# Set-up of the second attention layer: order of the first looks, three-part head copy, expert loads in the loop, row copies on another queue, six extra matmuls

**Profile.** One profiled execution on the slowest core, in us unless ns is written; L12 is line 12 of the kernel. 1 busy time (PEld: TensorE's weight loads), 2 busy tenths in 40 slices (PEclk: granted clock), 3 DMA queues, 4 the chain that ended last, 5 costly groups with the idle time before them and its releaser, 6 DMA issues. The chain is left out here.

```text
span 574.4 us, 7614 instructions; the slowest of 8 cores (564.0 to 574.4 us)
## 1 busy us (share of the span) xinstructions
PE 510.4 (89%) x2872; PEld 283.9 (49%) x2872; DVE 345.4 (60%) x566; ACT 266.1 (46%) x373; POOL 266.1 (46%) x162
## 2 busy tenths in 40 slices
PE   3865999999999999999999898977888777999998
PEld 2643444444444444444444433355664455555697
DVE  3645787686777766767577757246663676560321
ACT  2521454444534454454554434446453733345743
POOL 0400677967697669667776845032551201123000
PEclk9865999999999999999999988989997977799999
DMA  7201001100100101001001001042001959220000
GB/s 201 82 2 37 2 1 38 39 15 25 38 1 3 37 2 39 1 2 39 0 2 39 1 3 37 1 143 93 1 1 40 249 66 214 40 49 1 1 1 10
DMA packets 13192, 22.93 MB, mean 40 GB/s; under 512 B 5091, under 2 KB 8228, under 8 KB 13028
## 3 DMA queue, kind: packets, MB, share of 16 engines
q1 hardware_dynamic: 13156, 22.44, 15.6%
HBM read 17.44 MB, written 0.26 MB: 31 GB/s over the span
## 5 line engine op out<-in xcount | busy, mean ns | idle before, releaser
L572 POOL TENSOR_TENSOR psum_k<-psum_k,prob 128x1024 f32<-128x1024 f32 x90 | 215.7, 2396 | 107.9 <-DVE psum_k L728 76.9
L700 DVE TENSOR_REDUCE mx<-look 128x2 f32<-128x1024 f32 x128 | 156.6, 1224 | 90.2 <-PE look L859 90.1
L614 ACT ACTIVATE prob<-lane 128x1024 f32<-128x1024 f32 x128 | 124.7, 1022 | 159.3 <-PE lane L882 103.3
L902 PE MATMUL pv<-prob,c_all 128*64 128x512 f32 x512 | 125.3, 611 | 0.0
L859 PE MATMUL look<-k_lead,q_lead 64*128 64x512 f32 x256 | 66.0, 511 | 18.0 <-DVE mx L700 17.7
L859 PEld LDWEIGHTS look<-k_lead,q_lead 64*128 64x128 f32 x256 | 25.1, 193 | 87.5 <-DVE mx L700 61.9
L902 PEld LDWEIGHTS pv<-prob,c_all 128*64 128x64 f32 x512 | 31.4, 137 | 63.1 <-issue 50.4
L882 PE MATMUL lane<-q_lead,step_lead 64*128 64x512 f32 x256 | 51.9, 398 | 0.6 <-ACT prob L614 0.6
L882 PE MATMUL lane<-q_lead,step_rest 64*128 64x512 f32 x256 | 51.4, 393 | 0.0
L882 PE MATMUL lane<-q_rest,step_lead 64*128 64x512 f32 x256 | 51.4, 391 | 0.0
L1863 POOL TENSOR_SCALAR_AFFINE_SELECT prob<-prob 128x176 f32<-128x176 f32 (+2 forms) x32 | 13.9, 434 | 64.8 <-ACT prob L1829 64.8
(11 more groups left out here) (309 smaller groups left out, 706.1 us busy)
## 6 DMA issues: line engine op xcount, KB each, us to landing
w_all<-in_experts SPq DMA_DIRECT2D x9, 512.0 KB, 6.1
rb<-scratch_sums SPq DMA_DIRECT2D x16, 256.0 KB
kk<-k_head SPq DMA_DIRECT2D x4, 512.0 KB, 6.6
whole<-in_experts SPq DMA_DIRECT2D x3, 512.0 KB, 3.7
kk<-kr SPq DMA_DIRECT2D x1, 1536.0 KB, 9.7
cs<-in_cs SPq DMA_DIRECT2D x1, 1024.0 KB, 7.3
hidden<-in_hidden SPq DMA_DIRECT2D x1, 768.0 KB, 8.9
fkb<-in_fkb SPq DMA_DIRECT2D x1, 520.0 KB, 8.8
```

The costliest lines, as they stand in the source:

```text
L572: nc.gpsimd.tensor_tensor(total, total, prob[kt][:, :, :], ALU.add).then_inc(summed, 1)
L614: nc.scalar.activation(prob[kt][:, :, :], lane[kt % 2][:, :, :], ACT.Exp, scale=D0 ** -0.5).then_inc(exp_done, 1)
L700: nc.vector.reduce_max(mx[g % 2][:, x % 2, :, x // 2], look[:, :, :], AX.X).then_inc(look_read, 1)
L902: ins = nc.tensor.matmul(pv[D0 * h:D0 * (h + 1), :], m.c_all[:, kt, :], prob[kt][:, h, :], start=(kt == 0), stop=(kt == NT - 1))
```

**Timings so far.**

| stretch of core 0, us | what runs there | PE busy, us | DVE busy, us | ACT busy, us | granted clock | DMA, GB/s |
|---|---|---|---|---|---|---|
| 440 to 450 | latents, rotary parts, six expert loads | 9.23 | 5.80 | 3.83 | 1.00 | 258 |
| 455 to 459 | ScalarE's rotary copies, first head copy under way | 0.90 | 1.00 | 4.00 | 1.00 | 127 |
| 459 to 464 | first four looks | 4.51 | 3.36 | 2.76 | 0.66 | 86 |
| 464 to 469 | third quad's heads | 3.71 | 3.20 | 2.73 | 1.00 | 0 |
| 469 to 473 | last two looks of quad 0, first maximum | 2.07 | 3.18 | 0.33 | 0.73 | 125 |
| 473 to 477 | three looks of quad 1 | 2.88 | 3.72 | 0.00 | 0.50 | 151 |
| 477 to 482 | loop, quad 0 | 4.91 | 3.37 | 3.00 | 0.59 | 225 |
| 482 to 487 | loop, quad 0 | 3.23 | 1.53 | 1.37 | 1.00 | 205 |
| 487 to 492 | loop, quad 0 | 5.00 | 3.23 | 1.19 | 0.59 | 88 |
| 492 to 497 | loop, fourth quad's heads | 4.74 | 0.71 | 1.65 | 0.72 | 0 |
| 522 to 527 | loop, quad 3 | 4.93 | 0.43 | 4.11 | 1.00 | 3 |

**Reference program.**

```python
x = x + L0_attn(layernorm(x)); x = x + L0_ffn(layernorm(x))      # x: (2, 1024, 128)

# L1_attn: 16 heads of 8, and 32 rotary values that all heads share
c_kv = x @ W_kv_down                                   # x is the layernorm of the stream
k_rope = _rotary_apply(c_kv @ W_k_rope, cos, sin)
k = (c_kv @ W_k_up).reshape(Bb, Tt, NH, HD)
v = (c_kv @ W_v_up).reshape(Bb, Tt, NH, HD)
q = (x @ W_q).reshape(Bb, Tt, NH, HD)
q_rope = _rotary_apply(x @ W_q_rope, cos, sin)
scores = jnp.einsum('bqhd,bkhd->bhqk', q, k)
scores = scores + jnp.einsum('bqr,bkr->bqk', q_rope, k_rope)[:, None]
scores = scores / math.sqrt(HD + D_R)
scores = jnp.where(causal[None, None], -jnp.inf, scores)
w = jax.nn.softmax(scores, axis=-1)
attn = jnp.einsum('bhqk,bkhd->bqhd', w, v).reshape(Bb, Tt, D_MODEL)
x = x + attn @ W_o

# L1_ffn: eight experts and a shared one, 128 -> 512 -> 128, two chosen per token
x = x + L1_ffn(layernorm(x), ...)
```

**Change tried.**

- The six expert loads ahead of the second layer's list and the three behind `m` items become nine loads inside the loop, each after the exponential of units 0, 2 and 6 of quads 0, 1 and 2.
- `m`'s row copy is issued by ScalarE instead of SyncE. SyncE's copy of the rotary part for the third slot keeps its place in the list but no longer stands behind the row copy.
- `START1` puts all six looks of quad 0 and `m` ahead of the third quad's `K` and `Q`.
- The first quad's head copy: the keys' copy of 512 KB becomes four copies, heads 0 and 1, then `Q`, then heads 2 and 3; the first look waits for the former, the third look for the rest.
- In quad 3, score units 2 to 7 get a 128x512 matmul whose result is overwritten. The first look has five such clock-keeping matmuls in place of four.
- ScalarE's exponential table is loaded two items earlier. In the first layer a semaphore is merged with another.

```diff
@@ -444,9 +444,8 @@
         st_filled, exp_done, pv_done, ut_ready = sem("st_filled"), sem("exp_done"), sem("pv_done"), sem("ut_ready")
         summed, first_summed, last_summed, norm_done = sem("summed"), sem("first_summed"), sem("last_summed"), sem("norm_done")
         stepped, step_led, step_split = sem("stepped"), sem("step_led"), sem("step_split")
-        shift_filled, shift_read, value_filled, value_read, bias_filled = (sem("shift_filled"), sem("shift_read"),
-                                                                           sem("value_filled"), sem("value_read"),
-                                                                           sem("bias_filled"))
+        shift_filled, shift_read, value_filled, value_read = (sem("shift_filled"), sem("shift_read"),
+                                                              sem("value_filled"), sem("value_read"))
         piece_in, piece_led, piece_split = sem("piece_in"), sem("piece_led"), sem("piece_split")
         turned = whole[:, 0:BLK]
         normal = turned.rearrange("p (t e) -> p t e", e=P)
@@ -667,7 +666,7 @@
                                    ).then_inc(value_read, 1)
                 elif kind == "B":
 
-                    act.wait_ge(bias_filled, 1)
+                    act.wait_ge(value_filled, 2)
                     nc.scalar.activation(m.out_bias[:, :], lane[0][:, 0, 0:1], ACT.Identity, bias=m.bo[:, 0:1]
                                          ).then_inc(value_read, 1)
                     load_exp_table(nc, m)
@@ -939,7 +938,7 @@
                     for p in range(PAIRS):
                         ins = nc.tensor.matmul(lane[0][:, 0, 0:1], m.fo[:, p, :], m.bv[:, p:p + 1], start=(p == 0),
                                                stop=(p == PAIRS - 1))
-                    ins.then_inc(bias_filled, 1)
+                    ins.then_inc(value_filled, 1)
                 elif kind == "s":
                     look_at(g, x)
                 elif kind == "m":
@@ -1444,10 +1443,11 @@
 RING = 3
 LOOKS = 6
 SLOTS = 3
-
-
-
-START1 = "K Q K Q M M M M K Q M M m M M M".split()
+UNLOOKED = [("S", QUADS - 1, kt) for kt in range(2, NT)]
+
+
+
+START1 = "K Q K Q M M M M M M m M K Q M M".split()
 STEP1 = "S V M S V M S V u M S V t S V m M S V M S V M S V K Q".split()
 LAST1 = "V V V u t".split()
 BEHIND_S = 3
@@ -1516,14 +1516,13 @@
         st_filled, exp_done, seen_only, pv_cleared, pv_done, ut_ready, rs_ready = (
             sem("st_filled"), sem("exp_done"), sem("seen_only"), sem("pv_cleared"), sem("pv_done"), sem("ut_ready"),
             sem("rs_ready"))
-        weights_in = m.weights_in
+        weights_in, first_in = m.weights_in, sem("first_in")
         block = ctx.enter_context(nc.Block())
 
 
         ROPE_PUT = (1, 1, 32)
 
-        LOAD_BEHIND = [("m", 0, 0), ("m", 1, 0), ("m", 2, 0)]
-        FIRST_EXPERTS = NEXP + 1 - len(LOAD_BEHIND)
+        LOADS_AT = [("S", k, kt) for k in range(SLOTS) for kt in (0, 2, NT - 2)]
 
         def buffer(item):
             return ring[turn[item] % RING]
@@ -1577,34 +1576,36 @@
 
                     sp.wait_ge(st_filled, score_at(k - SLOTS, NT - 1) + 1)
                 dst, src = (kk[k % SLOTS], k_head[k % 2]) if kind == "K" else (qq[k % SLOTS], q_head[k % 2])
-                sp.dma_start(dst[HEAD:P, :, :].bitcast(F32), src[:, :].bitcast(F32)).then_inc(heads_in[k], 16)
-
-            def max_rows(item):
-                k = item[1]
-
-                sp.wait_ge(read, unit_at[item] + 1)
-                sp.dma_start(qq[k % SLOTS][ROW:ROW + 1, :, :].bitcast(F32), mrow[k % 2][:, :].bitcast(F32)).then_inc(row_in[k], 16)
+                if k:
+                    sp.dma_start(dst[HEAD:P, :, :].bitcast(F32), src[:, :].bitcast(F32)).then_inc(heads_in[k], 16)
+                    return
+                if kind == "Q":
+                    sp.dma_start(dst[HEAD:P, :, :].bitcast(F32), src[:, :].bitcast(F32)).then_inc(first_in, 16)
+                for g in range(2) if kind == "K" else range(2, 4):
+                    sp.dma_start(kk[0][HEAD:P, g, :].bitcast(F32), k_head[0][g:P:4, :].bitcast(F32)
+                                 ).then_inc(first_in if kind == "K" else heads_in[0], 16)
 
             def load_expert(x):
                 sp.dma_start(m.w1_all[:, x, :, :, :].rearrange("p a c e -> p (a c e)"),
                              d["experts1"][:, ds(2 * HID1 * x, 2 * HID1)]).then_inc(weights_in, 16)
 
-
-            for x in range(FIRST_EXPERTS):
-                load_expert(x)
+            def put_rope(slot):
+
+                sp.wait_ge(packed, len(ROPES))
+                for dst, src in ((kk[slot], kr), (qq[slot], qr)):
+                    sp.dma_start(dst[0:HEAD, :, :].bitcast(F32), src[0:HEAD, :].unsqueeze(1)
+                                 .to_broadcast([HEAD, 4, src.shape[1]]).bitcast(F32)).then_inc(rope_put[slot], 16)
+
             for item in order:
                 if item[0] in "KQ":
                     load_heads(item)
-                elif item[0] == "m":
-                    max_rows(item)
                 if item == ("m", 0, 0):
-
-                    sp.wait_ge(packed, len(ROPES))
-                    for dst, src in ((kk[SLOTS - 1], kr), (qq[SLOTS - 1], qr)):
-                        sp.dma_start(dst[0:HEAD, :, :].bitcast(F32), src[0:HEAD, :].unsqueeze(1)
-                                     .to_broadcast([HEAD, 4, src.shape[1]]).bitcast(F32)).then_inc(rope_put[SLOTS - 1], 16)
-                if item in LOAD_BEHIND:
-                    load_expert(FIRST_EXPERTS + LOAD_BEHIND.index(item))
+                    put_rope(SLOTS - 1)
+                if item in LOADS_AT:
+
+                    sp.wait_ge(exp_done, score_at(*item[1:]) + 1)
+                    load_expert(LOADS_AT.index(item))
+            sp.wait_ge(first_in, 48)
             for k in range(QUADS):
                 sp.wait_ge(heads_in[k], 32)
                 sp.wait_ge(row_in[k], 16)
@@ -1674,12 +1675,15 @@
                 _, k, x = item
                 if k == 0:
 
-                    keep_clocked(nc, m.wkv, m.cs[:, 0, :], buffer(item)[:, 0, 0:MINE], 1 if x else 4)
+                    keep_clocked(nc, m.wkv, m.cs[:, 0, :], buffer(item)[:, 0, 0:MINE], 1 if x else 5)
                 if x == 0:
 
                     if k < SLOTS:
                         pe.wait_ge(rope_put[k], ROPE_PUT[k])
-                    pe.wait_ge(heads_in[k], 32)
+                    pe.wait_ge(*((heads_in[k], 32) if k else (first_in, 48)))
+                if k == 0 and x == BY_VECTOR:
+
+                    pe.wait_ge(heads_in[0], 32)
                 if k == 0 and x == BY_VECTOR:
 
                     pe.wait_ge(rope_put_too, 1)
@@ -1700,6 +1704,10 @@
 
                     pe.wait_ge(row_in[k], 16)
                 lo = span(kt)[0]
+                if item in UNLOOKED:
+
+                    nc.tensor.matmul(buffer(item)[:, 0, :], qq[k % SLOTS][:, 0, 0:P], kk[k % SLOTS][:, 0, 0:BLK],
+                                     start=True, stop=True)
                 for g in range(4):
                     ins = nc.tensor.matmul(by_head(item)[:, g, lo:MINE], kk[k % SLOTS][:, g, ts(kt, P)], qq[k % SLOTS][:, g, lo:MINE],
                                            start=True, stop=True)
@@ -1803,6 +1811,13 @@
                     nc.scalar.copy(kk[k][0:HEAD, g, :], kr[0:HEAD, :].bitcast(F32))
                     ins = nc.scalar.copy(qq[k][0:HEAD, g, :], qr[0:HEAD, :].bitcast(F32))
                 ins.then_inc(put, 1)
+
+            def max_rows(item):
+                k = item[1]
+
+                act.wait_ge(read, unit_at[item] + 1)
+                nc.scalar.dma_start(qq[k % SLOTS][ROW:ROW + 1, :, :].bitcast(F32), mrow[k % 2][:, :].bitcast(F32)
+                                    ).then_inc(row_in[k], 16)
 
             for item in order:
                 kind, k, x = item
@@ -1815,9 +1830,9 @@
                         put_rope(1, 0, rope_put[1])
                         values(0, pv[1])
                         values(1, pv[0])
-                    if item == ("Q", 2, 0):
-
                         load_exp_table(nc, m)
+                elif kind == "m":
+                    max_rows(item)
                 elif kind == "S":
                     at, lo = score_at(k, x), span(x)[0]
 
@@ -1914,6 +1929,9 @@
                 if k >= 2:
 
                     v.wait_ge(heads_in[k - 2], 32)
+                    if item == ("K", 2, 0):
+
+                        v.wait_ge(first_in, 48)
                 if kind == "K":
                     dst, src, lead, c = k_head[k % 2][:, :], flat(item), signed[at % 2][:, :], 6
                 else:
```

**Outcome.** Run time went down by 0.83%.

The changed kernel took 570.00 us (median of 4 runs, 569.49 to 570.81) against 574.87 us of the kernel before beside it (4 runs, 573.83 to 575.73): a ratio of 0.9917 with a 95% interval of 0.9896 to 0.9939, 4.9 us or 0.8% faster. The profiled execution took 569.84 us; its slowest core is now core 6 with 568.1 us, and the cores span 562.3 to 568.1 us.

A forecast was written before the change was run, and what follows sets the result against it. Nothing was taken to run full: TensorE, VectorE and DMA landings take turns in one chain. Terms 2.5 + 1.8 + 1.0 - 1.4 - 0.3 = 3.6 us gained, so 571.6 us, range 568.0 to 574.5 us.

The forecast's parts named there:

- quad 0: In the loop's quad 0: earlier rotary copy removes a 1.77 us wait and perhaps 1 us of slow clock behind it.
- the extra matmuls: Six more 512-column matmuls in quad 3, where TensorE is nearly always busy: up to 2.2 us lost, taken as 1.4.
- the set-up: Before the first score unit: first look about 2 us and row some 5.5 us earlier, credited with only 2.5 us.
- the loads' contention: Expert loads in the loop share the engines with the fourth quad's head copy: another 0.3 us lost.
- The first look: In the set-up: with 384 KB instead of 640 KB ahead of it, it starts about 2 us earlier.
- The rival: Row crawls behind rotary copy, 1.2 GHz through quad 0, matmuls and contention cost in full: about 577.5 us; slower 0.08.

**Why the prediction was right, and where its sizes were off.**

The direction and the range were right: 571.6 us was forecast, in 568.0 to 574.5 us, and 570.0 us measured. Of the terms, two were right in size (quad 0 and the extra matmuls in quad 3), the set-up was half of what it measured, the loads' contention was not seen, and a loss in the tail was missing. That the total came within 1.6 us is in part luck: 2.6 us too little for the set-up and 1.1 us forgotten in the tail stand against each other.

**The main cause.** The gain of 4.9 us comes mainly from when two DMA copies leave, in combination. The rotary part of the third buffer slot (1.9 MB) now leaves as the first look starts instead of behind the first row of maxima, and the third quad's heads now stand behind that row instead of ahead of it. With the rotary copy alone held back until that row is made, the changed kernel was as slow as the kernel before (ratio 0.9987, interval 0.9963 to 1.0011); that run puts the rotary copy ahead of the third quad's head copies too, where it did not stand before, so it may price the late rotary copy too high. With the order alone undone half of the gain was gone (ratio 0.9956 instead of 0.9917), though these two intervals overlap (0.9926 to 0.9987 and 0.9896 to 0.9939); in the layer and tail, counted on each core from the layer's start, it cost 4.4 of 5.7 us. With only the rotary copy moved in the kernel before, the ratio was 0.9941, 1.5 of the 5.7 us in the layer and tail.

**The set-up, forecast 2.5 us, measured 5.1 us: the step that was mis-sized.** I forecast a first look 2 us earlier and a row that leaves 5.5 us earlier, and then credited the first score unit with only 2.5 us of that, since the third quad's heads and a row slowed by the rotary copy should take the rest. On the mean of the cores the first look came 3.6 us earlier and the row of maxima 8.1 us earlier, and 5.1 us of it reached the first exponential. Both things that I feared happened, but side by side. The row was slow: from its issue to its landing it took 6.5 us (6.2 to 7.1) where it had taken 3.6 us before. The third quad's heads took the same time beside it, so that they were paid once: on six cores the first score unit started 0.3 to 1.2 us after the landing, behind the heads, and on two it waited for the row (1.9 and 1.7 us). With the order undone the row had nothing beside it: TensorE stood for 5.35 us until it landed, and the first exponential came at 40.4 us after the layer's start instead of 35.1 us. There the row landed after 7.7 us, within 0.2 us of the third quad's query copy, which had been issued ahead of it. So the new order does two things: it takes the third quad's 640 KB from ahead of the row, and it puts that quad's computation beside it.

**The first look.** Copying two heads and the queries first, instead of all four heads, moved 384 KB instead of 640 KB ahead of it; with the copy in one piece again it came 3.0 us later (21.0 against 18.0 us). I had said 2 us. In the end this bought little: 1.8 us of layer and tail, and no difference in time (ratio 0.9908 with the copy in one piece, 0.9917 with the split).

**Quad 0, forecast 2.8 us, measured 2.9 us.** The forecast was 1.8 us for the wait of quad 2's first look and 1 us for the slow clock behind it. Both were there, and the wait ended 0.1 us after the rotary copy landed (486.01 on core 0). But the sizes were read on core 0, where quad 0 went from 19.3 to 15.7 us, and 2.9 us is the mean of unlike cores. Kernel before, cores 0 and 1:

```profile
486.10 0.70 PE L1689 MATMUL ring<-kk,qq 128*128 128x512 f32 x2 [1.77 <-issue]
...
492.32 3.17 PE L1667 MATMUL ring<-ck,wk_all 128*128 128x512 f32 x4
```

```profile
478.59 0.70 PE L1689 MATMUL ring<-kk,qq 128*128 128x512 f32 x2 [0.80 <-issue]
...
483.12 1.98 PE L1667 MATMUL ring<-ck,wk_all 128*128 128x512 f32 x4
```

On five cores the wait was 1.7 to 1.9 us, the granted clock 0.69 to 0.72 over the 18 us from the first exponential, and quad 0 took 19.3 to 20.4 us. On the three others the wait was 0.8 us, the clock 0.91, and quad 0 took 15.4 us, about as long as in the changed kernel (14.3 to 15.7 us). So about one more microsecond of waiting stood beside 4 to 5 us more of quad 0, at the slower clock; nearly the whole gain of quad 0 lies on five cores, and there the larger part of the loss had stood behind the wait, at the slower clock.

The single change of the rotary copy in the kernel before shortened quad 0 from 18.1 to 14.7 us. Held back in the changed kernel, it made quad 0 5.7 us longer (20.9 us), with waits of 1.3 to 3.7 us, 2.3 us on the mean. On the core with a wait of 2.40 us the granted clock was 0.50 for the next 5 us. So a wait of this kind cost two to two and a half times its length on the mean of the cores (1.4 us of wait against the 2.9 us gained, and 2.3 against 5.7 us).

The Trainium skill (TensorE: Matmul & The Clock Gate, Part 1) says that the array's clock is reduced by default and that activity releases it. By that, taking away TensorE's waits should pay beyond their length, and the traces of quad 0 agree: 1.98 us at 2.4 GHz against 3.78 us at 1.2 GHz for the same four matmuls.

**The extra matmuls, forecast 1.4 us, measured 1.3 us in quad 3, and 1.1 us more in the tail: the missing term.** Quad 3 took 11.5 us with them and 10.2 us without. What I did not forecast is the tail. In the changed kernel it took 44.2 to 44.3 us on six of the eight cores and 42.8 to 42.9 us on the other two, where all eight had 42.7 to 42.9 us before; without the extra matmuls all eight had 42.7 to 42.9 us again. On those six cores the clock is at 1.2 GHz at the start of the tail. Without the six matmuls the layer and tail took 127.9 us instead of 130.1 us; the ratios (0.9844 against 0.9917) point the same way, but their intervals overlap. Why the clock falls there is not settled: it fell on 20 of 40 cores with the matmuls and on one of 24 without. TensorE stands for 0.8 us at the start of the tail in both kernels, and the matmuls also move that stop 1.3 us later, so it may be the moment of the stop and not the busier stretch ahead of it; no run separates the two.

**The loads' contention, forecast 0.3 us, not seen.** Quad 1 took 13.9 us before and after. With the expert loads back in their old places the time was no different (ratio 0.9885, interval 0.9823 to 0.9946, against 0.9917).

**The rival.** I held it possible that the row crawls behind the rotary copy, that the clock stays at 1.2 GHz through quad 0 and that the kernel ends at 577.5 us. The first part came true and was hidden; the second did not: no look in quad 0 waited for a DMA any more, and the granted clock over the 18 us from the first exponential was 0.88 to 1.00 on all cores.

**What to carry to other kernels.**

When a small transfer gates the next stage, look at what was issued ahead of it, on any queue, for here it landed when that had landed, and at what work stands beside it: move bulk copies earlier and put independent work behind the small one's issue, both together, since each alone gave half or nothing here. Look for the copy whose landing ends a TensorE wait and add the slow clock behind the wait to its price. Matmuls put in to keep the clock up are to be tested alone: these six cost 2.2 us of the layer and tail.

**What the runs showed of the hardware that I had not expected.**

**A small copy landed when the bulk copies ahead of it had landed, on its own queue too.** The 4 KB row took 3.6 us from issue to landing in the kernel before, 5.3 us with only the rotary copy moved there, 6.5 us in the changed kernel and 7.7 us in that kernel with the old order. In each of these, and in the changed kernel with one head copy or without the extra matmuls, its last landing came within 0.6 us of that of the last copy issued ahead of it (-0.04 to 0.58 us over the eight cores of each, 48 in all, and over 0.3 us on three of them). In the first two the row was on SyncE's queue like the copies ahead of it, in the others on ScalarE's. The 3.6 us of the kernel before were no free transfer either: the third quad's query copy landed 0.1 to 0.3 us ahead of the row. A bulk copy issued in the same moment did not hold it so: with the rotary copy held back until the row was made, the row landed 2.1 to 3.5 us ahead of the keys' part of the rotary copy. The Trainium skill (DMA: Bandwidth & Descriptors, Queues, rings and completion order) says that each DMA engine takes turns between its queues packet by packet, and that a semaphore's increment lands only after every earlier write of that engine, across its queues. The first would let the row's data pass, and the trace does not agree: on core 0 of the changed kernel the row's 16 packets started at 464.80 us, 5.2 us after the issue, when the rotary copy was nearly through. The second agrees with the landings, but can account only for the last 1.1 us, up to 465.90. Why the packets start so late is open, and since no run changed the queue alone, so is the queue's share.

**The head copies moved at under a third of the loads' rate.** Windows of core 0, before: expert loads into 128 partitions, then the head copies into partitions 96 to 127 (the last two columns are the share of the DMA engines and GB/s):

```profile
446.00:450.00 4.00, 4.00 (x12) 2.00 (x11) 2.70 (x6) 2.07 (x3) 1.71 (x3) 1.00 1.02 419
455.00:459.00 4.00, 0.90 (x5) 0.45 (x3) 1.00 (x2) 4.00 (x7) 0.00 (x0) 1.00 1.09 127
```

The engines are as busy (1.02 and 1.09) at 419 GB/s as at 127 GB/s. At 127 GB/s the 256 KB less ahead of the first look are worth 2.1 us, an estimate, and 3.0 us were measured, so the rate explains most of it and not all. The two stretches differ in more than the partitions (the loads come from HBM, the head copies from SBUF), and no run separates these. The Trainium skill (SBUF — State Buffer, Door 1: The DMA port swizzle) gives 189 GB/s at 1 MiB for a range of 32 partitions that reaches half of the ports. The direction agrees; the rate measured here, for copies from SBUF to SBUF, is lower (127 GB/s).

**Issuing costs time on ScalarE too.** The row's issue took 1.09 to 1.23 us on ScalarE's queue in the set-up and 0.63 us in the loop; on SyncE it had taken 0.76 us and 0.71 us.
